# Expert tiles of two widths, and a rebuilt routing series

## What was changed

Each expert is padded to a multiple of 128 slots. There are 44 half-tiles: 18 steps of two, and then 8 steps of one, so 26 steps as before; an expert whose number of half-tiles is odd puts its last one among the single steps. The single steps use half the columns everywhere, and are written out one by one where the others run in loops. The placement arithmetic now counts pairs and single half-tiles, and its operations wait for what they read only, and not each for the one before it. The tables of integers that the one-hot rows are compared with are in half precision, the one-hot rows have a buffer of their own (`hot16`), ScalarE multiplies them by the row's own number, the 44 comparisons for `slot16` become four of 11 rows each, and the two products with the gates move from GpSimd, ahead of the row numbers, to VectorE, behind them. The table of experts is worked out there too.

```diff
 ST = SUB * P
-NS = (2 * IMAGES * TOK + EXPERTS * (ST - 1)) // ST
+NA = (2 * IMAGES * TOK + EXPERTS * (P - 1)) // P
+PAIRS = (NA - EXPERTS) // SUB
+NS = PAIRS + NA - SUB * PAIRS
 OUTSIDE = 8192
-NA = NS * SUB
...
+NS16 = 11
...
+def width(s_):
+
+    return SUB if not isinstance(s_, int) or s_ < PAIRS else 1
+
+
+def ahead(s_):
+
+    if isinstance(s_, int):
+        return SUB * min(s_, PAIRS) + max(s_ - PAIRS, 0)
+    return SUB * s_
+
+
+def ahead_by_parity(s_, p):
+
+    if isinstance(s_, int):
+        return sum(width(i) for i in range(p, s_, 2))
+    return s_ - p
...
-        sub_of = sb("sub_of", [TT, NR])
-        place_in = sb("place_in", [TT, NR])
-        gate_low = sb("gate_low", [TT, NR])
+        sub_of = sb("sub_of", [TT, NR], f16)
+        place_in = sb("place_in", [TT, NR], f16)
+        ratio = sb("ratio", [TT, NR])
+        gate_low = sb("gate_low", [TT, NR], f16)
         gate_high = sb("gate_high", [TT, NR], f16)
-        iota16 = sb("iota16", [TT, P], f16)
+        tables16 = sb("tables16", [TT, P + NA + NR], f16)
+        iota16, subs16, tiles16 = tables16[:, 0:P], tables16[:, P:P + NA], tables16[:, P + NA:]
...
+        hot16 = qxbuf[0:TT, 0:NR * NA // 2].bitcast(f16).rearrange("p (n a) -> p n a", a=NA)
...
+        def used(v, s_):
+
+            return v if width(s_) == SUB else v.rearrange("p (c n) -> p c n", n=ST)[:, :, 0:P]
...
             def slot_t(s_, p):
-                pe.wait_ge(xs_in[p], 16 * SUB * ((s_ - p) // 2 + 1) if isinstance(s_, int) else 8 * SUB * (s_ - p) + 16 * SUB)
+                pe.wait_ge(xs_in[p], 16 * ahead_by_parity(s_, p) + 16 * width(s_))
                 if not isinstance(s_, int) or s_ >= 1:
                     pe.wait_ge(xe, s_)
-                for j in range(SUB):
+                for j in range(width(s_)):
                     x16 = xs[p][:, j, 0:DIM].bitcast(f16)
...
-                hi_a, hl_b, lo_a = (xt16[:, p, i, :] for i in range(3))
+                n1 = width(s_) * P
+                hi_a, hl_b, lo_a = (xt16[:, p, i, 0:n1] for i in range(3))
                 for c in range(HC):
-                    o = ps_h(p)[:, c * ST:(c + 1) * ST]
+                    o = ps_h(p)[:, c * ST:c * ST + n1]
                     terms = ((w1ah, hi_a, P), (w1ah, lo_a, P), (w1al, hi_a, P), (w1bh, hl_b, P),
-                             (w1bl, xl16[:, p, :], D1 + 2))
+                             (w1bl, xl16[:, p, 0:n1], D1 + 2))
                     for n, (w, xx, k) in enumerate(terms):
...
             pe.wait_ge(where_ready, 1)
+            pe.wait_ge(own_ready, 1)
             for n in range(NR):
-                pe.wait_ge(slot_ready, n + 1)
+                if n % NS16 == 0:
+                    pe.wait_ge(slot_ready, n // NS16 + 1)
                 last = nc.tensor.matmul(psum[:, 5, 0:2 * NA].rearrange("p (f a) -> p f a", f=2),
                                         slot16[n // NT][:, n % NT, :], where16[:, :, n, :],
                                         start=(n == 0), stop=(n == NR - 1))
             last.then_inc(where_done, 1)
 
 
-            pe.wait_ge(onehot_used, 2)
+            pe.wait_ge(gates_ready, 2)
             for n in range(NR):
                 last = nc.tensor.matmul(psum[:, 7, 0:2 * NA].rearrange("p (f a) -> p f a", f=2),
                                         slot16[n // NT][:, n % NT, :], gates16[:, :, n, :],
 
...
-            with pe.Fori(4, NS - 3, 2) as s_:
+            with pe.Fori(4, PAIRS - 2, 2) as s_:
                 both(s_, 0)
                 both(s_ + 1, 1)
-            slot_t(NS - 1, 1)
-            h_step(NS - 2, 0)
-            y_step(NS - 4, 0)
+            for s_ in range(PAIRS - 2, NS - 1):
+                both(s_, s_ % 2)
             h_step(NS - 1, 1)
-            y_step(NS - 3, 1)
-            y_step(NS - 2, 0)
-            y_step(NS - 1, 1)
+            for s_ in range(NS - 3, NS):
+                y_step(s_, s_ % 2)
 
...
-                link(V.tensor_scalar(onehot, onehot, -float(EXPERTS), float(EXPERTS), ALU.mult, ALU.add))
-                link(V.tensor_tensor(onehot, onehot, rc("iota"), ALU.add))
-                link(V.tensor_reduce(gm[:, 3, :], onehot, AX, ALU.min))
-                link(V.tensor_tensor(onehot, rc("iota"), wide(gm[:, 3, :]), ALU.is_equal))
-
+                link(V.tensor_tensor(onehot, onehot, rc("order"), ALU.mult))
+                link(V.tensor_reduce(gm[:, 3, :], onehot, AX, ALU.max))
+                link(V.tensor_tensor(onehot, onehot, wide(gm[:, 3, :]), ALU.is_equal))
...
-            link(V.tensor_scalar(second[:, :, :], first[:, :, :], -1.0, 1.0, ALU.mult, ALU.add))
-            link(V.tensor_tensor(logits[:, :, :], logits[:, :, :], second[:, :, :], ALU.mult))
-            link(V.tensor_scalar(second[:, :, :], first[:, :, :], -3.0e38, None, ALU.mult))
-            link(V.tensor_tensor(logits[:, :, :], logits[:, :, :], second[:, :, :], ALU.add))
+            link(V.scalar_tensor_tensor(out=logits[:, :, :].rearrange(flat), in0=first[:, :, :].rearrange(flat),
+                                        scalar=-3.0e38, in1=logits[:, :, :].rearrange(flat), op0=ALU.mult,
+                                        op1=ALU.add))
             find(second[:, :, :], gm[:, 1, :])
             valid = rc("valid").rearrange("p a t -> p (a t)")
-            for one_hot in (first, second):
-                link(V.tensor_tensor(one_hot[:, :, :], one_hot[:, :, :], wide(valid), ALU.mult))
-            V.tensor_tensor(oh[:, :, :], first[:, :, :], second[:, :, :], ALU.add).then_inc(oh_ready, 1)
-
+            link(V.tensor_tensor(oh[:, :, :], first[:, :, :], second[:, :, :], ALU.add))
+            V.tensor_tensor(oh[:, :, :], oh[:, :, :], wide(valid), ALU.mult).then_inc(oh_ready, 1)
             V.tensor_tensor(gm[:, 1, :], gm[:, 1, :], gm[:, 0, :], ALU.subtract).then_inc(gdiff, 1)
-            dve.wait_ge(gexp, 1)
-            link(V.tensor_scalar(gm[:, 0, :], gm[:, 1, :], 1.0, 1.0 / GS, ALU.add, ALU.mult))
-            link(V.reciprocal(gm[:, 0, :], gm[:, 0, :]))
-            link(V.tensor_tensor(gm[:, 1, :], gm[:, 1, :], gm[:, 0, :], ALU.mult))
-            gate = gm[:, 0:2, :].rearrange("p i t -> p (i t)")
-            link(V.tensor_copy(gate_high[:, :], gate))
-            link(V.tensor_tensor(gate_low[:, :], gate, gate_high[:, :], ALU.subtract))
...
+            counts, ranks = (bank[i][0:TT, 0:NT * EXPERTS] for i in (1, 0))
+            filled = logits[:, :, :].rearrange(flat)[:, 0:EXPERTS * 2 * MAXT].rearrange(
+                "p (e k) -> p e k", k=2 * MAXT)
+            lower = logits[:, 0:2 * EXPERTS, :]
+            dve.wait_ge(ranked, 1)
+            total = mark(V.tensor_reduce(start, counts.rearrange("p (t e) -> p e t", e=EXPERTS), AX, ALU.add))
+            counted = mark(V.tensor_copy(cnt[:, :, :].rearrange(flat), counts))
+            dve.wait_ge(gchain, total)
+            held = mark(V.tensor_tensor(filled, down(start, 2 * MAXT), rc("thr"), ALU.is_gt))
+            dve.wait_ge(gchain, counted)
+            for e in range(3):
+                prefix(e)
+            dve.wait_ge(gchain, held)
+            of_tiles = mark(V.tensor_reduce(parts.rearrange("p i e -> p e i"),
+                                            filled.rearrange("p e (i k) -> p e i k", i=2), AX, ALU.add))
+            for e in range(3, 5):
+                prefix(e)
+            dve.wait_ge(gchain, of_tiles)
+            odd = mark(V.tensor_tensor(parts[:, 0, :], parts[:, 0, :], parts[:, 1, :], ALU.subtract))
+            for e in range(5, 7):
+                prefix(e)
+            dve.wait_ge(gchain, odd)
+            under = mark(V.tensor_tensor(
+                lower.rearrange("p (i e) f -> p i e f", i=2),
+                parts.rearrange("p i (a f) -> p i a f", a=1).to_broadcast([TT, 2, EXPERTS, EXPERTS]),
+                rc("tri8").rearrange("p (i e) f -> p i e f", i=1).to_broadcast([TT, 2, EXPERTS, EXPERTS]), ALU.mult))
+            scanned = mark(prefix(7))
+            dve.wait_ge(gchain, under)
+            early = mark(V.tensor_reduce(before.rearrange("p i e -> p (i e)"), lower, AX, ALU.add))
+            dve.wait_ge(gchain, scanned)
+            offset = mark(V.tensor_tensor(cnt[:, :, :].rearrange(flat), ranks, cnt[:, :, :].rearrange(flat),
+                                          ALU.subtract))
+            dve.wait_ge(gchain, early)
+            upto = mark(V.tensor_tensor(through, before, parts, ALU.add))
+            begun = mark(V.tensor_scalar(start, before[:, 1, :], float(ST), None, ALU.mult))
+            dve.wait_ge(gchain, offset)
+            placed = mark(V.tensor_tensor(place[:, :, :], place[:, :, :], cnt[:, :, :], ALU.add))
+            dve.wait_ge(gchain, upto)
+            based = mark(V.tensor_scalar(base, through[:, 1, EXPERTS - 1:EXPERTS], float(SUB), float(SUB * PAIRS),
+                                         ALU.mult, ALU.max))
+            limits = mark(V.tensor_scalar(limit, through[:, 1, :], float(ST), None, ALU.mult))
+            dve.wait_ge(gchain, placed)
```

(161 more changed lines are left out.)

33 lines of the change are left out of this document (15 added, 18 removed).

## The computation

```python
logits = xn @ gate_w
top_logits, top_idx = jax.lax.top_k(logits, TOP_K)
top_gates = jax.nn.softmax(top_logits, axis=-1)
gates = jnp.zeros((T, EXPERTS), xn.dtype).at[jnp.arange(T)[:, None], top_idx].set(top_gates)
h = jax.nn.gelu(jnp.einsum('td,edh->teh', xn, w1) + b1, approximate=False)
y = jnp.einsum('teh,ehd->ted', h, w2) + b2
return jnp.einsum('ted,te->td', y, gates)
```

## Where the time went without the edit

| | |
|---|---|
| time, median of 3 runs (lowest to highest) | 669.48 us (668.65 to 675.2) |
| the profiled execution: time, span | 677.94 us, 676.0 us |
| TensorE busy, share of the span | 587.1 us, 87% |
| VectorE busy | 383.3 us, 57% |
| ScalarE busy | 238.5 us, 35% |
| GpSimd busy | 345.9 us, 51% |
| chain that ended last, by engine | PE 46%, DMA 15%, issue 12%, POOL 10%, DVE 9%, ACT 6% |
| first transpose of the first expert step | 472.40 us |

### Profiler output for the unedited kernel

How to read it: one execution, slowest core, us unless ns; L and a number is a source line. 1 busy time by engine, 2 the same in 40 slices (tenths; PEclk the granted TensorE clock), 3 DMA queues, 4 the chain that set the end, 5 groups by cost and what they waited for, 6 DMA issues and landing times.

```text
span 676.0 us, 20207 instructions
## 1 busy us (share of the span) xinstructions
PE 587.1 (87%) x7240; PEld 514.2 (76%) x7241; DVE 383.3 (57%) x869; ACT 238.5 (35%) x501; POOL 345.9 (51%) x530
## 2 busy tenths in 40 slices
PE   5798999999999699999999996206899999999981
PEld 5798888778787488888888885105788889898870
DVE  2343368787887245767777763576345354444540
ACT  0001145545443216565656543100443333333310
POOL 1343036565655320444444546352568888888653
PEclk9899599999999659999999997556899999999996
DMA  5646001122120000213023102100133433433232
GB/s 166 235 161 184 11 1 48 47 81 59 47 81 14 1 1 3 63 34 83 12 81 93 40 13 69 42 0 18 53 43 56 57 58 53 62 54 58 41 36 24
DMA packets 30416, 38.64 MB, mean 57 GB/s; under 512 B 3970, under 2 KB 24939, under 8 KB 30378
## 3 DMA queue, kind: packets, MB, share of 16 engines
q1 hardware_dynamic: 20394, 27.90, 13.9%
q0 software_dynamic: 9984, 10.23, 10.3%
HBM read 29.06 MB, written 9.06 MB: 56 GB/s over the span
## 4 chain that ended last, share of the span: by engine, by line
PE 46%; DMA 15%; issue 12%; POOL 10%; DVE 9%; ACT 6%; SPq 1%; DVEq 1%; POOLq 0%; ACTq 0%
DMA out<-wqka,row_of 12%; PE psum L384 9%; POOL out L1333 7%; PE psum L403 6%; PE psum L352 5%; PE psum L441 5%; DVE mx L757 3%; PE psum L599 3%; PE psum L424 3%; DMA embbuf<-in_x 2%; PE psum L457 2%; PE psum L465 2%; ACT ptbuf L1106 2%; DVE wqka L1031 2%; PE psum L492 2%
## 5 line engine op out<-in xcount | busy, mean ns | idle before, releaser
L1224 POOL TENSOR_SCALAR vareps<-meanvar 111x1 f32<-111x1 f32 x88 | 32.1, 365 | 165.1 <-DVE meanvar L700 165.1
L1333 POOL DMA_INDIRECT out<-wqka,row_of x52 | 93.4, 1797 | 33.3 <-DVE wqka L1031 19.9
L1106 ACT ACTIVATE ptbuf<-psum 111x666 f32<-111x666 f32 x88 | 59.0, 723 | 104.1 <-PE psum L441 104.1
L757 DVE TENSOR_REDUCE mx<-psum 111x6 f32<-111x666 f32 x88 | 70.5, 842 | 21.3 <-PE psum L424 21.3
L1031 DVE TENSOR_SCALAR wqka<-psum,gate_of 128x192 f32<-128x192 f32 x52 | 19.4, 413 | 88.9 <-DMA out<-wqka,row_of 78.6
L599 PE MATMUL psum<-wqka,w1ah 128*128 128x256 f16 x312 | 60.4, 275 | 0.2 <-issue 0.2
L1192 ACT ACTIVATE qxbuf<-psum 128x1536 f32<-128x1536 f32 x26 | 37.7, 1452 | 61.8 <-PE psum L599 50.0
L352 PE MATMUL psum<-embbuf 128*111 128x192 f32 x264 | 48.4, 347 | 11.1 <-DMA embbuf<-in_x 10.9
L1228 POOL TENSOR_TENSOR rstd<-vareps,half 111x1 f32<-111x1 f32 (+1 forms) x88 | 52.8, 600 | 5.9 <-POOL vareps L1224 1.4
L352 PEld LDWEIGHTS psum<-embbuf 128*111 128x111 f32 x264 | 46.0, 189 | 12.8 <-issue 12.4
L612 PE MATMUL psum<-w2h,wqkb 128*128 x312 | 51.2, 246 | 0.0
(11 more groups left out here) (186 smaller groups left out, 1517.3 us busy)
## 6 DMA issues: line engine op xcount, KB each, us to landing
embbuf<-in_x SPq DMA_DIRECT2D x11, 666.0 KB, 3.9
embbuf<-in_w SPq DMA_DIRECT2D x24, 192.0 KB, 3.9
embbuf<-in_w SPq DMA_DIRECT2D x8, 576.0 KB, 4.2
embbuf<-in_w SPq DMA_DIRECT2D x8, 384.0 KB, 3.4
xrows<-xall SPq DMA_DIRECT2D x10, 144.0 KB, 1.9
out<-h SPq DMA_DIRECT2D x2, 432.0 KB, 3.1
out<-wqka,row_of POOLq DMA_INDIRECT x52, 3.6
wqka<-in_wqk_a SPq DMA_DIRECT2D x1, 768.0 KB
```

The lines of the kernel that those rows point to most:

```text
L757: last = V.tensor_reduce(mx[:, :].rearrange("p (i c) -> p i c", c=SLOT)[:, i:i + 2, 0:MT], s_ps[0:TT, i:i + 2, 0:MT * TT].rearrange("p i ( ...
L1106: A.activation(pt[:, i:i + 2, :], s_ps[0:TT, i:i + 2, 0:MT * TT], ACT.Exp, scale=HD ** -0.5).then_inc(s["exp"], 1)
L1333: pool.indirect_dma_start(out, bass.IndirectOffsetOnAxis(ap=row_of[:, a:a + 1], axis=0), yg[:, s_ % 2, j, :], None, bounds_check=last_row, ...
```

## A guess before measuring

The scatter chain, 4.3 us a narrow step, was taken to bound those steps, with TensorE at about 4 us. Narrow steps -20 us and routing -5 us sum to -25 us, so 644.5 us; range 636 to 653 us.

## On the chip

The kernel now needs 3.2% less time.

| | before | changed |
|---|---|---|
| time, median of 4 runs (lowest to highest) | 671.12 us (668.65 to 675.2) | 649.77 us (647.92 to 653.15) |
| ratio, 95% interval | | 0.9682 (0.9611 to 0.9753) |
| span of the profiled execution | 676.0 us | 651.4 us |
| first routing operation on VectorE | 429.86 us | 425.18 us |
| row numbers ready, after that | 37.85 us | 25.87 us |

The change is 21.4 us faster by the medians. The two profiled executions differ by 24.6 us, but 4.7 us of that lies ahead of the routing series, where nothing was changed (429.86 against 425.18 us). The rest comes to 19.9 us: 8.0 us in the routing series (42.54 - 34.52), 11.3 us in the expert stage and 0.6 us behind it.

What follows compares the result with a forecast made beforehand.

Steps and rivals of the forecast that it cites:

- the narrow steps: Expert stage: eight half-width steps take 34 us, where six took 7 us each and the draining last two about 6.1 us: -20 us.
- the earlier start of the expert stage: Routing ahead of the expert stage: row numbers about 9 us earlier, about 4 us given back before TensorE's first transposes: -5 us.
- the chain of scatters: GpSimd scatters in half-width steps: 3.53 us of landing plus about 0.7 us of restart, 4.3 us, sets the step.
- The second layer: TensorE in half-width steps: the second layer halves from 2.97 to 1.5 us.
- short matmuls limited by the array's weight loads: Fixed-expert run's rival, TensorE half-width steps: 30 matmuls stay at 3.0 us, only about 1 us a step goes; no chance given.
- the cost of reading code that is written out: Follow-up rival, half-width steps: code run once limits; a loop's second pass goes toward 4.3 us a step; no chance given.
- Row numbers: Routing series: with GpSimd's gate products off their path, row numbers come about 9 us earlier.
- the more elaborate placement: Routing series: the more elaborate placement arithmetic costs about 3.5 us.
- fewer operations ahead of it: Routing series, ahead of the placement arithmetic: fewer operations return 2 us.
- What is given back behind the row numbers: Between row numbers and TensorE's first transposes: VectorE's gate products and their 44 matmuls give back about 4 us of 9.
- GpSimd's two gate products: Routing series: products of 4.01 and 4.53 us stand between the one-hot rows and VectorE's next operation; now off the path.
- The strongest way to the other side: Narrow steps stay about 7 us (scatter latency, fresh code), VectorE's gate products delay the start 8 us: 677 us; slower, chance 0.03.

## Looking back

### Why the prediction was right in sum, and where two of its terms were off

The forecast was 644.5 us, 25 us less, with a range of 636 to 653 us; the time is 649.77 us, 21.4 us less. Its two parts were the narrow steps (-20 us) and the earlier start of the expert stage (-5 us). Measured in the traces, they are -11.9 us (11.3 us from the first transpose to the last scatter's issue, 0.6 us behind it) and -8.0 us. The first fell 8.1 us short and the second brought 3.0 us more; that the sum came this close is in part luck.

**The main cause of the result.** Both halves of the change count, the narrow steps for more. Of the 19.9 us that the traces show from the first routing operation on, 6.7 us come with the new routing series alone, as the kernel with it and the old tiles of 256 slots shows (its time was some 9 us less than before, ratio 0.9867, 0.9815 to 0.9918). The other 13.2 us come with the narrow tiles: the stretch from the first transpose to the last scatter's issue is 195.53 us before, 194.67 us with the routing series alone and 184.26 us with the narrow steps, 10.4 us less; the 44 half-tiles in place of 52 shorten the routing series by another 2.2 us, and the end by 0.6 us.

**The term that was mis-sized most: a narrow step was put at 4.3 us, and four of the eight took TensorE 6.1 to 6.4.** The forecast gave the eight narrow steps 34 us in place of 54 for the last eight wide ones; from scatter to scatter they took 43.5 us in place of 53.8. It had TensorE at about 4 us, by counting matmuls with half the columns, and let the chain of scatters set the pace. In the changed kernel TensorE set it in the middle of the narrow steps, where GpSimd waited 4.5 to 4.7 us a step for what comes from it. The second layer came nearly as forecast (1.5 us forecast, 1.7 measured), but the first took 3.0 us and not 2.1 in five of the eight steps, and 1.06 us a step was idle. The sum left out TensorE's own register work: two lookups of the step's expert and the address arithmetic between the matmuls, the same 43 instructions in a narrow step as in a wide one. The wide steps show no such idle time in the chain, and their 30 matmuls of 256 columns take 3.30 us; with 128 columns this work is not hidden. With a fixed expert in the narrow steps, and so without that work, TensorE's step fell to 3.70 us, the 30 matmuls to 1.70 us and the eight narrow steps to 36.7 us: the scatters set the pace then, mostly with 4.2 to 4.4 us each, which is what the forecast had priced. From first transpose to last scatter that kernel took 177.24 us, 18.3 us less than before. So this work is worth about 7 of the 9.5 us by which the eight steps were missed. Two rivals fell: short matmuls limited by the array's weight loads (as many loads ran at 57 ns a matmul), and the cost of reading code that is written out (in a loop's second pass the 30 matmuls still took 2.98 us). In the trace the two lookups of a step, 0.30 us each and followed by more register operations, stand in the 1.06 us of idle time, and the address arithmetic stands among the matmuls that take 1.34 us longer; no run took one of them away alone. A fall of the granted clock from 629 us on adds about 1.3 us to one of the narrow second layers (3.06 us where it took 1.7).

**The term that was too small: the routing series.** Row numbers were forecast about 9 us earlier and came 12.0 us earlier (37.85 to 25.87 us after the first routing operation). With the gate products put back on GpSimd in the changed kernel they came at 32.4 us, so 6.5 of the 12.0 us go to the products and 5.5 us to the rest of the rebuilt series, which the forecast had priced at a loss: 3.5 us for the more elaborate placement, less 2 us for fewer operations ahead of it. (The 9 us less the 4 given back are already the 5 of its sum, so that loss is in it only if the 9 us are net of it, which it doesn't say.) The 2 us ahead came as forecast: the placement starts 6.49 us after the first routing operation where it started after 8.46 us. But the placement takes 6.25 us, 0.2 us more than before and not 3.5, with 34 operations in place of 25. They no longer wait for one another one by one, and many of them start before the one ahead has ended; that this is what pays for them was not tested alone. The other 3.7 us lie between the placement and the row numbers, with the product by the row's own number on ScalarE, merged comparisons and fewer half-tiles; no run took these apart. What is given back behind the row numbers was sized rightly, about 4 us: 8.65 us to the first transpose where it was 4.69.

**Right in number, but not by the wait alone: GpSimd's products.** The forecast said that GpSimd's two gate products stand between the one-hot rows and VectorE's next operation, and that the row numbers gain when they leave the path. That holds, as the 6.5 us show. But the semaphore that VectorE waits for is not all that held it. The kernel before, with a buffer of its own for the one-hot rows and no such wait, had its row numbers at 37.7 us as ever, and VectorE's 2.54 us product lasted 6.36 us, until 2.4 us after GpSimd was done. At the first transpose, moving the products is worth 2.6 us and not the 5 us of the sum, since 4 us is given back; the rest of the 8.0 us is the rest of the series. The half-precision tables were priced at no gain an element, and had none: 2.54 us for 2288 elements either way.

**The strongest way to the other side** was 677 us, from narrow steps that stay at 7 us and products of VectorE's that delay the start by 8 us. Its first half came partly true, for another reason than the ones it gave (scatter latency, fresh code); its second did not, as the delay of 4 us was smaller than what the products had cost on GpSimd, 6.5 us.

### What to carry to other kernels

When a tile is made narrower, count what doesn't shrink with it: lookups and address arithmetic on TensorE's sequencer cost 2.6 us of a 6.3 us step here (3.70 us without them), and the row that tells of it is "issue" in the chain, with matmuls of the same shape further apart than in a kernel without that work (101 against 57 ns). Work on GpSimd that is off the critical path by its semaphores can still be on it, if VectorE works beside it on operations with two inputs in SBUF; compare the durations of VectorE's operations with and without GpSimd's, and move the work behind the path rather than give it a buffer. Two changes in one diff are sized by one run with one of them undone.

### What the runs showed of the hardware that was not expected

- VectorE's and GpSimd's products alternated strictly when both were ready: 5.39 us for a product that takes 2.17 us alone, 5.36 us for one of GpSimd's whose like took 3.42. The half-precision product with a scalar is held as well (4.67 us beside GpSimd, 0.6 us of it after GpSimd's product had ended).
- GpSimd's indirect issues are slowed beside VectorE's products too: 2.27 and 1.77 us (452.97 and 455.54 us in the changed kernel's timeline), against 1.0 us before. It cost nothing here, since the first transpose (459.70 us) waited for the gate matmuls.
- The first narrow layers are fast: in the first three narrow steps, each behind a wide second layer, the 30 matmuls took 2.06 to 2.17 us (the first at 583.00 us in the chain of the changed kernel), and about 3.0 us in the other five. As these rows read, the sequencer had run ahead of the array during the wide layers and spent that lead; no run took this apart.
- In the changed kernel the granted clock fell to 0.50 of full speed, the 1.2 GHz level, from 629 us on, after narrow steps with 1.06 us of idle time each, and a narrow second layer took 3.06 us where it had taken 1.7. In the kernel with narrow steps in a loop the clock fell only at 640 us, after steps with 1.3 us of idle time each; there the same layer, step 23, still ran in 1.72 us, and the stretch to the last scatter was 0.8 us shorter (183.44 us). So the idle time alone doesn't tell when it falls.
